# Four turns in the body of each engine's loop in place of two

## The diff under test

The looped part of the schedule holds four turns in its body and runs 15 passes. The turns written out ahead of it and behind it stay; so do the loops of GpSimd and SyncE.

```diff
+LOOP = 4
@@ schedule
             for n in range(-2, 2):
                 turn(stages, n, n // 2)
-            with eng.Fori(1, B // 2 - 1) as i:
-                turn(stages, LoopTurn(i * 2, 0), i)
-                turn(stages, LoopTurn(i * 2 + 1, 1), i)
+            with eng.Fori(0, (B - 4) // LOOP) as i:
+                for q in range(LOOP):
+                    turn(stages, LoopTurn(i * LOOP + 2 + q, q % 2), i * (LOOP // 2) + 1 + q // 2)
             for n in range(B - 2, B + 1):
                 turn(stages, n, n // 2)
```

## The program it belongs to

```python
h = tok(x)                                        # 64 x 36 x 64
h = concatenate([h, txt(x_txt)], axis=1)          # 4 layers of norm, W1, gelu, W2; 64 x 113 x 64
h = h + attn(layernorm(h))                        # two scans over 113 steps, 16 states, 128 channels
h = h + ffn(layernorm(h))                         # per head: top 16 of 64 + 64 keys, top 16 of the sums,
                                                  # gather of 16 rows of a 32768 x 128 table, attention
```

## Baseline

| | us |
|---|---|
| median of 3 runs | 9447.3 (9442.2 to 9455.17) |
| the profiled execution's own time | 9445.08 |
| its span in the profile | 9443.1 |
| PE busy (matmuls) | 6764.1, 72% |
| DVE busy | 6539.3, 69% |
| POOL busy | 6014.1, 64% |
| ACT busy | 2631.8, 28% |
| granted TensorE clock, mean | 0.646 of full |

### Profiler output for the unedited kernel

One profiled execution on the slowest core, in us unless ns is written; L12 is line 12 of the kernel. 1 busy time (PEld: TensorE's weight loads), 2 busy tenths in 40 slices (PEclk: granted clock), 3 DMA queues, 4 the chain that ended last, 5 costly groups with the idle time before them and its releaser, 6 DMA issues.

```text
span 9443.1 us, 143221 instructions
## 1 busy us (share of the span) xinstructions
PE 6764.1 (72%) x42008; PEld 6022.9 (64%) x42008; DVE 6539.3 (69%) x22984; ACT 2631.8 (28%) x7114; POOL 6014.1 (64%) x6344
## 2 busy tenths in 40 slices
PE   4777777767777777677777776777777767777775
PEld 3666666666666666666666666666666666666665
DVE  5767767776677677776776776767767767676674
ACT  3222222222222222222222222222232222222320
POOL 2666666666666666666666666666666666666666
PEclk7656656666666666666666665666666666666666
DMA  1111111111111111111111111111111111111111
GB/s 41 48 49 45 48 48 46 49 46 46 50 46 46 49 46 50 46 46 49 46 46 50 46 49 45 46 50 46 45 50 46 50 46 46 49 46 45 51 44 48
DMA packets 233706, 444.10 MB, mean 47 GB/s; under 512 B 118976, under 2 KB 131264, under 8 KB 232640
## 3 DMA queue, kind: packets, MB, share of 16 engines
q0 software_dynamic: 202752, 415.64, 16.0%
q1 hardware_dynamic: 22784, 16.10, 0.8%
q10 hardware_dynamic: 7296, 1.85, 0.1%
HBM read 431.33 MB, written 1.85 MB: 46 GB/s over the span
## 4 chain that ended last, share of the span: by engine, by line
PE 39%; DVE 34%; issue 16%; ACT 7%; POOL 2%; DVEq 1%; DMA 0%; ACTq 0%; POOLq 0%; SPq 0%
PE head_bank L1068 14%; PE row_bank L1068 7%; PE text_bank L1068 6%; PE wide_bank L1068 6%; DVE state L564 5%; PE mix_bank L1068 3%; DVE state L726 3%; DVE state L722 3%; DVE dense_w L803 2%; POOL G L426 2%; ACT L905 2%; ACT hid L905 2%; PE hidden_bank L1068 2%; DVE state L789 1%; DVE pos L693 1%
## 5 line engine op out<-in xcount | busy, mean ns | idle before, releaser
L426 POOL DMA_INDIRECT G<-table,rows x6336 | 6004.5, 948 | 3385.0 <-issue 1903.2
L1068 PE MATMUL head_bank<-spread,G 128*128 128x128 f32 x12672 | 1838.2, 308 | 45.9 <-DMA G<-table,rows 45.9
L1068 PEld LDWEIGHTS head_bank<-spread,G 128*128 128x128 f32 x12672 | 1754.1, 223 | 58.9 <-issue 58.9
L803 DVE SCALAR_TENSOR_TENSOR dense_w<-row_bank,e1T 128x226 f32<-128x226 f32 x1024 | 398.6, 389 | 666.5 <-PE row_bank L1068 666.3
L1068 PE MATMUL row_bank<-bc_parts,own_row 128*128 128x113 bf16 x4096 | 535.4, 295 | 419.6 <-DVE state L574 394.0
L1068 PEld LDWEIGHTS row_bank<-bc_parts,own_row 128*128 128x128 bf16 x4096 | 375.8, 138 | 564.9 <-DVE state L574 486.1
L590 DVE TENSOR_TENSOR state<-state,row_bank 128x452 f32<-128x452 f32 x512 | 302.1, 621 | 583.9 <-PE row_bank L1068 583.9
L1068 PE MATMUL text_bank<-hid,wide 128*128 128x77 f32 x2048 | 455.1, 392 | 312.6 <-ACT hid L905 312.6
L1068 PEld LDWEIGHTS text_bank<-hid,wide 128*128 128x128 f32 x2048 | 405.5, 294 | 363.3 <-ACT hid L905 363.1
L1068 PE MATMUL hidden_bank<-hn,wide 128*128 128x77 f32 x2048 | 440.6, 385 | 244.1 <-DVE hn L500 244.1
L1068 PEld LDWEIGHTS hidden_bank<-hn,wide 128*128 128x128 f32 x2048 | 408.8, 296 | 281.7 <-DVE hn L500 264.7
(11 more groups left out here) (230 smaller groups left out, 13578.3 us busy)
## 6 DMA issues: line engine op xcount, KB each, us to landing
G<-table,rows POOLq DMA_INDIRECT x6336, 2.5
xin<-patches SPq DMA_DIRECT2D x64, 108.0 KB, 2.3
wide<-wide_w SPq DMA_DIRECT2D x1, 3761.0 KB, 13.0
tok_i<-tokens SPq DMA_DIRECT2D x64, 38.5 KB, 3.2
dense_tab<-table SPq DMA_DIRECT2D x2, 1024.0 KB, 21.4
fused<-res ACTq DMA_DIRECT2D x64, 28.2 KB
slim<-slim_w SPq DMA_DIRECT2D x1, 528.5 KB, 15.1
```

The costliest lines, as they stand in the source:

```text
L426: g.indirect_dma_start(out=G[:, j, :], out_offset=None, in_=table, in_offset=bass.IndirectOffsetOnAxis(ap=rows[:, p, t:t + 1], axis=0)).th ...
L803: v.scalar_tensor_tensor(out=part, in0=both[:, 0], scalar=float(TOP), in1=e1T[:, :].unsqueeze(1).to_broadcast([128, UNIT, T]), op0=ALU.is_ ...
L1068: return t.matmul(o, lhsT, rhs, start=start, stop=stop)
```

## A guess before measuring

No single engine was taken to bound the kernel, but a chain of waits between TensorE, VectorE and ScalarE. 15 jumps x 3.56 us = 53 us off 9447 us gave 9394 us; predicted 9395 us, range 9380 to 9421 us.

## On the chip

New time over old: 0.9952, so close to no change.

The changed kernel takes 9402.38 us at the median (9398.7 to 9412.68), the kernel before 9447.3 us. The ratio is 0.9952, with a 95% interval of 0.9937 to 0.9967. It is a gain of 45 us, or half a per cent.

The account below looks back on a forecast made before the run.

Parts of the forecast that it names:

- The jump's price: Turns that begin with a jump back: each jump costs 3.56 us, so 15 fewer jumps save 53 us.
- both pauses: Idle before VectorE's token copy (1.9 us) and TensorE's first matmul (about 3.4 us) at each jump; both on the path.
- the pause itself: Idle time at the jump back: about 2 us of the 3.56; if only 1.9 us returns, 28 us and 9419 us.
- The slower matmuls: After TensorE's pause: twelve matmuls take 2.50 us, not 1.54, as TensorE comes out at a lower speed.
- The way to the other side: Longer body: more register work or dearer jumps, for instance 1 us per looped turn, 9454 us; slower by over 0.2%: 0.04.

## Afterwards

### Why the prediction was right in its direction and size, and where it missed

**The cause.** In the kernel before, every second turn begins with a jump back of the loop. Such a turn took 146.7 us and one without 143.4 us, so a jump costs 3.3 us; halving the passes took 15 of 29 jumps away, 49.5 us, and the time fell by 45 us (9447.3 to 9402.38 us). With twenty turns in the body it fell by 66 us, and with the loop rewritten in the new form but two turns in the body it stayed (9450.8 us, ratio 1.0004). So it is the number of jumps.

**The jump's price was sized from too few turns.** The prediction reckoned 3.56 us a jump, from one pair of successive turns (143.30 and 146.86 us). The mean over the 29 jumps of the same trace is 146.71 less 143.41, or 3.30 us. By it 15 jumps give 49.5 us and 9398 us, where the prediction had 53 us and a likeliest time of 9395 us. This term was sized 4 us too large, of the 7 us by which the time lay above the forecast.

**The other part is turns that the prediction took to be plain.** It let every turn without a jump cost 143.3 us. Nine of them took about 145 us in the changed kernel's profiled execution, 13.6 us in all, where the kernel before had none after its first two looped turns. That difference is one between executions and not shown to come from the change: with the loop in the new form and two turns in the body, which has all 29 jumps, eight turns were slow, four of them with a jump (148.8 us in place of 146.7 us), and cost 13.8 us; with four turns on TensorE and VectorE and two on ScalarE two turns were slow and cost 3.2 us. The sum for the two profiled spans is then 49.5 us of jumps, less 13.6 us, plus 4.3 us because the first two looped turns were slow before (146.17 and 144.96 us) and were plain after, which is 40 of the 42.8 us between them; of the rest 1.7 us lie outside the 60 looped turns, and the remainder is scatter among them. The slow turns are TensorE's clock: the same 64 matmuls of the dense sum take 9.19 us in a plain turn and 10.33 us in a slow one, and the granted clock of the 15 us around them is 0.83 against 0.74 (its two levels are 2.4 and 1.2 GHz). The two windows of the kernel after, plain turn first, all engines and then these matmuls and their weight loads alone:

```profile
1418.50:1433.50 15.00, 15.00 (x114) 14.72 (x113) 12.66 (x113) 1.24 (x3) 11.34 (x13) 0.83 0.21 54
1995.90:2010.90 15.00, 15.00 (x103) 14.72 (x102) 11.86 (x113) 0.97 (x2) 11.34 (x13) 0.74 0.21 54
...
1418.50:1433.50 15.00, 9.19 (x64) 9.01 (x64) 0.83 0.21 54
1995.90:2010.90 15.00, 10.33 (x64) 10.15 (x64) 0.74 0.21 54
```

When the changed kernel ran again, ten turns were slow (two of them with a jump), mostly others, and cost 15.6 us. The Trainium skill, page "TensorE: Matmul & The Clock Gate", section "What's actually happening", says that the number of matmuls that one kernel runs at the lower clock at its start differs from run to run. The moved turns here are a difference of that kind between executions, in the middle of the kernel. What puts such a turn at one place and not at another stays open.

**Which pause the path waits for was left vague, and it is neither alone.** The prediction put both pauses on the path, VectorE's of 1.9 us and TensorE's of about 3.4 us (3.6 us without three short waits outside the loop), and called about 2 us of the cost the pause itself; it did not say which of the two the chain waits for, or whether either would do. A kernel that makes only TensorE's jumps fewer took 9447.11 us (ratio 1.0), one that makes only VectorE's fewer 9448.75 us (1.0002), and one that makes both fewer and leaves ScalarE's 9394.48 us (0.9948). From VectorE's copy of the row indices to its comparison of keys it is, at the median, 4.74 us without a jump, 6.65 us where VectorE jumps and TensorE does not, 6.49 us where TensorE jumps and VectorE does not, 6.66 us where both do, and 4.74 us where ScalarE alone jumps. The two pauses lie side by side, and each by itself delays the opening of the turn by nearly what both do: 1.91, 1.75 and 1.92 us. The sum came out close because the change removed them together.

**The slower matmuls did come back with the jump, but not because TensorE leaves the pause slower than it entered it.** The prediction counted them at 1.56 us a jump and took from twelve matmuls, 1.54 us in one turn and 2.50 us in the next, that TensorE comes out of the pause at a lower speed. In the changed kernel the same twelve take 1.54 us in a turn without a jump and 2.40 us in one with; the turn's excess over a plain one grows about there from 2.0 us to 3.4 us and is 3.3 us at the end. So the second part is about 1.3 us, 3.3 less 2.0.

```profile
3074.42 1.54 PE L1069 MATMUL head_bank<-spread,G 128*128 128x128 f32 x12
...
3363.90 2.40 PE L1069 MATMUL head_bank<-spread,G 128*128 128x128 f32 x12
```

The granted clock was low already. Windows of these two turns, the plain one's two first, each from the row copy to 13.0 us behind it and from 13.5 to 20.0 us, and at last the one with a jump from 20.4 to 23.4 us:

```profile
3058.65:3071.65 13.00, 9.90 (x47) 8.10 (x46) 12.60 (x27) 2.29 (x8) 9.10 (x10) 0.50 0.27 57
3072.15:3078.65 6.50, 3.46 (x38) 2.94 (x38) 5.29 (x17) 2.31 (x6) 4.82 (x6) 1.00 0.20 52
3345.58:3358.58 13.00, 7.93 (x36) 6.27 (x36) 10.69 (x24) 2.17 (x8) 9.08 (x10) 0.50 0.24 61
3359.08:3365.58 6.50, 4.77 (x28) 4.27 (x28) 4.86 (x14) 2.42 (x6) 4.82 (x6) 0.50 0.19 50
3366.00:3369.00 3.00, 1.42 (x19) 0.98 (x18) 2.36 (x7) 0.00 (x0) 2.32 (x3) 1.00 0.21 53
```

The clock stands at its low level (0.50, 1.2 GHz) at the start of both turns and rises to the full one 13.5 us behind the row copy in the plain turn, but only 20.1 us behind it in the turn with a jump. The same holds over the whole trace of the kernel before: in its 29 plain turns the clock rises at 13.1 to 13.6 us, in its 29 turns with a jump at 20.2 us or later. So the price of a jump is the delay of about 2 us and, behind it, matmuls that still run at the low level because the rise comes more than 6 us later.

**The way to the other side did not open.** It was feared that a longer body needs more work on registers or makes each jump dearer. The instructions fell by 16 a pass removed, turns with a jump took 146.7 us at the median with two, four and twenty turns in the body, and plain turns stayed at 143.4 us.

**What the pause is.** The queue that brings instructions to TensorE moved 409 packets before and 379 after, and 379 as well where TensorE alone had four turns: 30 packets for 15 jumps, two a jump, each of 16.3 KB (6.70 less 6.21 MB over 30). VectorE with four turns alone took the other queue from 465 to 435, two a jump as well, there of 8.3 KB (3.81 less 3.56 MB over 30). So after each jump instructions are fetched anew. And they are fetched in the pause: in every pause of TensorE at a jump, 29 in the kernel before and 14 in the changed one, exactly one packet of its queue starts, 0.5 to 1.2 us after the pause begins. The two queues of the kernel before, of TensorE alone with four turns and of VectorE alone with four, and TensorE's queue within one pause of the changed kernel (3347.68 to 3351.45 us):

```profile
q8 instruction: 409, 6.70, 0.3%
q14 instruction: 465, 3.81, 0.1%
...
q8 instruction: 379, 6.21, 0.3%
q14 instruction: 465, 3.81, 0.1%
...
q8 instruction: 409, 6.70, 0.3%
q14 instruction: 435, 3.56, 0.1%
...
q8 instruction: 1, 0.02, 2.3%
```

The Trainium skill, page "Runtime: NRT & Kernel Launch", section "Instruction fetch mechanics", says that instructions come in blocks of 16 KiB, read ahead in order, and that a taken branch whose target is not held forces a fetch before the engine can go on; the packets and the pauses agree, with TensorE's packets of that size and VectorE's of half of it. That the fetch is what fills the 1.9 and the 3.6 us is argued from that rule and from the packets, and not shown: no run here took the fetch away and left the jump.

### What to carry to other kernels

A jump back of a hardware loop has a price that the trace shows: look for idle time by "issue" that recurs once a pass on the first instruction of the body, and compare whole turns with and without it, over all of them and not over one pair. Put more turns into the bodies of all engines whose pause delays the chain, at once: here TensorE and VectorE, and not ScalarE. With one of the two alone nothing was gained, as the pauses lie side by side. Where the work between jumps is 290 us and a jump costs 3.3 us, the whole of it is worth about one per cent, and to halve the jumps once more (7 fewer, 23 us by the same price) would not be far above what slow turns at a lower granted clock cost in one execution of the changed kernel (13.6 and 15.6 us).

### What the runs showed that was not expected

- TensorE's and VectorE's pauses (3.6 and 1.9 us) at the same jump hide each other; ScalarE's costs the chain nothing at all.
- A slow turn can also be one with a jump: it then takes 148.7 to 148.9 us in place of 146.7 us. With these counted, slow turns cost 4.3 us in the kernel before and 13.8 us in the new form with two turns, both with all 29 jumps; 10.4 and 9.2 us with four turns on TensorE or on VectorE alone; 13.6 and 15.6 us in the two executions of the changed kernel, and 3.2 us with ScalarE left at two turns. So four turns in the body are not shown to bring more of them than two. With twenty turns it was 28.3 us, in one trace; whether the long body brings them was not tried.
- Slow turns mostly come in pairs of successive turns.
- Bodies of twenty turns run through with pauses of 0.3 to 0.6 us away from the jump, 3.4 us in all over the whole span.
